# Even and odd halves in a Fourier-domain attention kernel, and row statistics on another engine

### Which function is being tuned?

```python
# x: (32, 2048, 1024); Wq, Wk, Wv: (1024, 1024); w_gate, w_up: (2816, 1024); w_down: (1024, 2816)
h = layernorm(x)                                   # no weights, eps 1e-5
q, k, v = h @ Wq.T, h @ Wk.T, h @ Wv.T
fk = rfft(k); fk = fk / (abs(fk) + 1e-8)
fq = rfft(q); fq = fq / (abs(fq) + 1e-8)
fkv = cumsum(fk * rfft(v), axis=sequence)
x = x + h + irfft(fkv * conj(fq), n=1024)
h = layernorm(x)
# fp4(a): blocks of 16, scale = max|a|/6, values rounded to the FP4 grid, times the scale
g = silu(fp4(h) @ fp4(w_gate).T) * (fp4(h) @ fp4(w_up).T)
out = x + fp4(g) @ fp4(w_down).T
```

### What was edited?

The table now has its frequencies ordered even first, then odd, and only 512 of its 1024 rows. Rows e and e+512 of a weight are added for the even frequencies and subtracted for the odd ones (`wfold`), and each half of the product needs 4 contraction blocks in place of 8. G16 is written back in the old order. The inverse makes the even part and the odd part of the first 512 outputs, 8 matmuls in all, and `x2` adds them with sign + and - to the two halves of the row in three operations; it also applies the first normalisation's residual, which GpSimd did in a pass of its own. The factor 2/1024 moves into the constant matrices of the running sum. The row's mean and variance come from two ScalarE passes with an accumulator (`lnsum`, `lnsq`) in place of VectorE's bn_stats. In the prologue the 8 weight blocks alternate with the last 8 folds, with a second set of buffers. The `carry` matmuls are issued one turn later, after the k projection.

```diff
+        def wfold(i):
+            ki, c = divmod(i, 4)
+            r = ki % 2
+            v.wait_ge(s_wf[i % 3], 16 * (i // 3 + 1))
...
+            v.tensor_tensor(We[r][:, c * D:(c + 1) * D], wf[i % 3][:, 0, :], wf[i % 3][:, 1, :],
+                            ALU.add).then_inc(s_we, 1)
+            v.tensor_tensor(Wo[r][:, c * D:(c + 1) * D], wf[i % 3][:, 0, :], wf[i % 3][:, 1, :],
+                            ALU.subtract).then_inc(s_wo, 1)
...
+        for j in range(NPRE):
+            wfold(4 + j)
+            wq_a(j)
+            wq_b(j)
...
-                for ec in range(8):
+                for c in range(4):
...
+                    table = by_half(F16b[:, c * D:(c + 1) * D])
+                    pe.matmul(PSA[n % 3][:, 0:512], we[:, c * D + dc * 128:c * D + (dc + 1) * 128],
+                              table[:, 0], start=(c == 0), stop=(c == 3))
+                    mm = pe.matmul(PSA[n % 3][:, 512:1024],
+                                   wo[:, c * D + dc * 128:c * D + (dc + 1) * 128],
+                                   table[:, 1], start=(c == 0), stop=(c == 3))
...
-            for kk in range(8):
-                for hh in range(2):
+
+            for hh, blocks in enumerate(((0, 1, 4, 5), (2, 3, 6, 7))):
+                for kk in blocks:
                     mm = pe.matmul(dst[:, hh * 512:(hh + 1) * 512], wT[r][:, kk, :],
-                                   A16[:, kk * D + hh * 512: kk * D + (hh + 1) * 512],
-                                   start=(kk == 0), stop=(kk == 7))
+                                   A16[:, kk * 512:(kk + 1) * 512],
+                                   start=(kk == blocks[0]), stop=(kk == blocks[3]))
...
             proj(i, "k", PSA[(4 * i) % 3], s_k)
+            if i >= 2:
+                carry(i - 2)
...
-            if i >= 1:
-                carry(i - 1)
...
     def x2(v, t):
         i = t % NXA
+        ev, od = inv_dst(t)[:, 0:512], inv_dst(t)[:, 512:1024]
+        x = x_sb[i]
+        x3 = x[:].rearrange("p (h n) -> p h n", h=2)
         v.wait_ge(s_inv, t + 1)
-        v.wait_ge(s_xa, t + 1)
-        v.scalar_tensor_tensor(x_sb[i][:], inv_dst(t)[:], INV_N2, x_sb[i][:], ALU.mult,
+        v.wait_ge(s_xln, t + 1)
+        v.wait_ge(s_rs, 4 * t + 4)
+        v.scalar_tensor_tensor(x3, x3, rp1[:, i:i + 1],
+                               ev.unsqueeze(1).broadcast_to((128, 2, 512)), ALU.mult,
                                ALU.add).then_inc(s_x2, 1)
+        v.wait_ge(s_x2, 3 * t + 1)
+        v.scalar_tensor_tensor(x[:, 0:512], x[:, 0:512], nmn[:, i:i + 1], od, ALU.add,
+                               ALU.add).then_inc(s_x2, 1)
+        v.scalar_tensor_tensor(x[:, 512:1024], x[:, 512:1024], nmn[:, i:i + 1], od, ALU.add,
+                               ALU.subtract).then_inc(s_x2, 1)
...
+        def ln_mean(t):
...
+            g.tensor_scalar(lneg[r][:], lsum[r][:], -1.0 / D, None, ALU.mult).then_inc(s_ln, 1)
...
-            g.wait_ge(s_rs, 4 * t + 4)
-            g.wait_ge(s_xln, t + 1)
-            g.tensor_scalar(x_sb[i][:], x_sb[i][:], rp1[:], nmn[:], ALU.mult,
-                            ALU.add).then_inc(s_xa, 1)
...
+        def lnsum(t):
+            r = t % 2
+            s.wait_ge(s_x[t % NXA], 16 * (t // NXA + 1))
             if t >= 2:
-                s.wait_ge(s_xlT[t % 2], 16 * (t // 2))
-            s.activation(xln[t % 2][:], x_sb[t % NXA][:], ACT.Identity, bias=nmn[:],
-                         scale=rsn[:]).then_inc(s_xln, 1)
+                s.wait_ge(s_xlT[r], 16 * (t // 2))
+                s.wait_ge(s_ln, t - 1)
+            s.activation(xln[r][:], x_sb[t % NXA][:], ACT.Identity,
+                         accum_out=lsum[r][:]).then_inc(s_ls, 1)
+
+        def lnsq(t):
+            r = t % 2
+            s.wait_ge(s_ln, t + 1)
+            s.wait_ge(s_ls, t + 1)
+            if t >= 2:
+                s.wait_ge(s_rs, 4 * (t - 1))
+            s.activation(xln[r][:], x_sb[t % NXA][:], ACT.Square, bias=lneg[r][:],
+                         accum_out=lsq[r][:]).then_inc(s_lq, 1)
...
             s.copy(fv[r][:], PSA[(4 * i + 2) % 3][:]).then_inc(s_ev, 1)
+            if i + 2 < NT:
+                lnsum(i + 2)
             u = uu[:, :, 0:513]
...
             s.activation(nn[:, :, 0:513], u, ACT.Exp, scale=-1.0).then_inc(s_ch, 1)
+            if i + 2 < NT:
+                lnsq(i + 2)
...
         for i in range(NT + 1):
             if i >= 3:
                 x2(v, i - 3)
-            if 1 <= i and i + 1 < NT:
-                lnstat(i + 1)
```

More of the change, by code:

```diff
@@ L31, in host_consts @@
         return _CONST_CACHE
[L32 to L36, removed]
+    e = np.arange(512, dtype=np.int64)
+    f = np.concatenate([np.arange(0, 512, 2), np.arange(1, 512, 2)]).astype(np.int64)
+    fc = np.concatenate([f, [512]])
+    mc = ((256 - np.outer(e, fc) + 512) % 1024) - 512
+    ms = ((-np.outer(e, f[1:]) + 512) % 1024) - 512
     mc[mc == -512] = 0
     ms[ms == -512] = 0
-    MF = np.concatenate([mc, ms[:, 1:512]], axis=1).astype(np.int16)
+    MF = np.concatenate([mc, ms], axis=1).astype(np.int16)
     t = np.arange(128)
-    U = (t[:, None] <= t[None, :]).astype(np.float16)
+    U = ((t[:, None] <= t[None, :]) * (2.0 / 1024.0)).astype(np.float16)
     _CONST_CACHE.update(MF=MF, U=U)
@@ L58, in build @@
     h_wd = nc.dram_tensor("wd", [D, DFF], F32, kind="ExternalInput").ap()
-    h_mf = nc.dram_tensor("mf", [D, D], I16, kind="ExternalInput").ap()
+    h_mf = nc.dram_tensor("mf", [D // 2, D], I16, kind="ExternalInput").ap()
     h_u = nc.dram_tensor("u", [128, 128], F16, kind="ExternalInput").ap()
@@ L77, in build @@
     NQ = 2
-    stats = SB("stats", [128, 12])
-    mv = SB("mv", [128, 2])
+    lsum = [SB(f"lsum_{r}", [128, 1]) for r in range(2)]
+    lneg = [SB(f"lneg_{r}", [128, 1]) for r in range(2)]
+    lsq = [SB(f"lsq_{r}", [128, 1]) for r in range(2)]
     vtmp = SB("vtmp", [128, 1])
     rsn = SB("rsn", [128, 1])
-    nmn = SB("nmn", [128, 1])
-    rp1 = SB("rp1", [128, 1])
+    nmn = SB("nmn", [128, NXA])
+    rp1 = SB("rp1", [128, NXA])
     qbm = SB("qbm", [128, 64])
     qinv = SB("qinv", [128, 64])
-    qsd = SB("qsd", [128, 64])
+    qsd = [SB(f"qsd_{r}", [128, 64]) for r in range(2)]
     st2 = [SB(f"st2_{r}", [128, 12]) for r in range(2)]
@@ L104, in build @@
         S1 = lambda n, s, d=F32: scope1.enter_context(nc.sbuf_tensor(n, s, d))
-        F16b = S1("f16b", [128, 8 * D], F16)
-        W16a = S1("w16a", [128, 8 * D], F16)
-        wraw = [S1(f"wraw_{i}", [128, D]) for i in range(3)]
+        F16b = S1("f16b", [128, 4 * D], F16)
+        We = [S1("we_0", [128, 4 * D], F16)]
+        Wo = [S1("wo_0", [128, 4 * D], F16)]
+        wf = [S1(f"wf_{i}", [128, 2, D]) for i in range(2)]
+        qnp = S1("qnp", [128, D], F16)
     WgT = SB("wgT", [128, 8 * DFF], F16)
@@ L112, in build @@
         G16 = {k: SA(f"g16_{k}", [128, 8 * D], F16) for k in "kqv"}
-        A16 = SA("a16", [128, 8 * D], F16)
+        A16 = SA("a16", [128, 8 * 512], F16)
+        wf.append(SA("wf_2", [128, 2, D]))
         x_sb = [SA(f"x_{i}", [128, D]) for i in range(NXA)]
@@ L123, in build @@
             SP_ = lambda n, s, d=F32: scopeP.enter_context(nc.sbuf_tensor(n, s, d))
-            W16b = SP_("w16b", [128, 8 * D], F16)
+            We.append(SP_("we_1", [128, 4 * D], F16))
+            Wo.append(SP_("wo_1", [128, 4 * D], F16))
             angb = [SP_(f"angb_{r}", [128, D]) for r in range(2)]
@@ L180, in build @@
     s_mf = [SEM(f"mf{i}") for i in range(4)]
-    s_wraw = [SEM(f"wraw{i}") for i in range(3)]
-    s_w16, s_gpe, s_g, s_r16 = map(SEM, ("w16", "gpe", "g", "r16"))
+    s_wf = [SEM(f"wf{i}") for i in range(3)]
+    s_we, s_wo, s_gpe, s_g, s_r16 = map(SEM, ("we", "wo", "gpe", "g", "r16"))
     s_aT = SEM("aT")
@@ L186, in build @@
     s_st = [SEM(f"st{i}") for i in range(NXA)]
-    s_bn, s_rs, s_xln, s_xa = map(SEM, ("bn", "rs", "xln", "xa"))
+    s_ls, s_ln, s_lq, s_rs, s_xln = map(SEM, ("ls", "ln", "lq", "rs", "xln"))
     s_xlT = [SEM(f"xlT{r}") for r in range(2)]
@@ L194, in build @@
     s_qz = SEM("qz")
+    s_qs = SEM("qs")
     s_qT = [SEM("qT0"), SEM("qT1")]
@@ L213, in bc, with by_half, qnb @@
         return ap.unsqueeze(2).broadcast_to((128, n, 16))
+    def by_half(ap):
+        return ap.rearrange("p (h g f) -> p g h f", h=2, g=2)
+    QZ, QM = 6, 4
+    def qnb(j):
+        return qnp if j < NPRE and j % 2 == 1 else qn
     def nst(j, r):
@@ L304, in xstore @@
     def xstore(g, t):
-        g.wait_ge(s_x2, t + 1)
+        g.wait_ge(s_x2, 3 * t + 3)
         g.dma_start(h_x2[row(t):row(t) + 128, :], x_sb[t % NXA][:]).then_inc(s_st[t % NXA], 16)
@@ L332, in xnorm @@
         else:
-            s.wait_ge(s_qz, 7 * NW)
+            s.wait_ge(s_qs, NW)
         s.activation(xf[:], xr[t % NX][:], ACT.Identity, bias=nm2[t % 2][:],
@@ L473, in gu @@
         if n < 2:
-            pe.wait_ge(s_x2, NT - 2 + n)
+            pe.wait_ge(s_x2, 3 * (NT - 2 + n))
         elif n == 2:
@@ L497, in down @@
             else:
```

(173 more changed lines are left out.)

### What did one profiled run look like?

One profiled execution on the slowest core, in us unless ns is written; L12 is line 12 of the kernel. 1 busy time (PEld: TensorE's weight loads), 2 busy tenths in 40 slices (PEclk: granted clock), 3 DMA queues, 4 the chain that ended last, 5 costly groups with the idle time before them and its releaser, 6 DMA issues.

```text
span 3003.9 us, 44152 instructions; the slowest of 8 cores (2992.3 to 3003.9 us)
## 1 busy us (share of the span) xinstructions
PE 2867.4 (95%) x13688; PEld 1339.2 (45%) x13688; DVE 2579.3 (86%) x3778; ACT 990.9 (33%) x1059; POOL 651.9 (22%) x787
## 2 busy tenths in 40 slices
PE   6789999999999996999999999999999999999998
PEld 2334444444444442444444444444444444444443
DVE  4589999999999966888888988888888988898885
ACT  3366666667666661111111111111111111111110
POOL 0255555555455540000000000000000000000000
PEclk9999999999999997999999999999999999999999
DMA  8667766667777755232222232322232232322321
GB/s 248 136 155 176 172 154 158 147 149 172 155 166 170 161 134 177 72 72 76 71 69 78 65 76 71 70 75 72 70 78 70 71 78 63 77 70 71 75 65 44
DMA packets 566057, 325.38 MB, mean 108 GB/s; under 512 B 519104, under 2 KB 519104, under 8 KB 564800
## 3 DMA queue, kind: packets, MB, share of 16 engines
q1 hardware_dynamic: 544944, 241.81, 37.2%
q0 software_dynamic: 19728, 78.65, 6.7%
q10 hardware_dynamic: 1152, 2.10, 0.2%
HBM read 127.96 MB, written 78.64 MB: 69 GB/s over the span
## 4 chain that ended last, share of the span: by engine, by line
PE 70%; DVE 8%; issue 8%; ACT 6%; POOL 5%; DMA 3%; SPq 0%; DVEq 0%; ACTq 0%; POOLq 0%
PE psd L501 20%; PE psa L480 20%; PE psa L483 20%; PE psa L902 7%; PE psa L938 2%; POOL uu L654 2%; ACT uu L728 1%; DVE qbm L221 1%; POOL q L663 1%; DVE w L832 1%; PE psa L891 1%; ACT uu L739 1%; ACT uu L737 1%; ACT uu L735 1%; ACT nn L743 1%
## 5 line engine op out<-in xcount | busy, mean ns | idle before, releaser
L480 PE MATMUL psa<-wgT,xqT 128*128 128x512 f16 (+1 forms) x3072 | 1088.7, 362 | 21.3 <-DVE hf L397 15.1
L483 PE MATMUL psa<-wuT_sb,xqT 128*128 128x512 f16 (+1 forms) x3072 | 1085.3, 362 | 0.0
L344 ACT ACTIVATE sil<-psa 128x512 f32<-128x512 f32 (+1 forms) x384 | 215.5, 562 | 1412.7 <-PE psa L483 1406.7
L501 PE MATMUL psd<-wdT_sb,hqT 128*128 128x512 f16 x2816 | 620.3, 380 | 4.8 <-DMA hqT<-hq 4.8
L480 PEld LDWEIGHTS psa<-wgT,xqT 128*128 128x128 f16 x3072 | 301.2, 98 | 339.6 <-issue 27.0
L483 PEld LDWEIGHTS psa<-wuT_sb,xqT 128*128 128x128 f16 x3072 | 301.2, 98 | 316.2 <-issue 3.6
L501 PEld LDWEIGHTS psd<-wdT_sb,hqT 128*128 128x128 f16 x2816 | 276.0, 98 | 325.5 <-issue 8.1
L311 POOL DMA_DIRECT2D out<-xr x64 | 39.7, 620 | 1236.6 <-DVE xr L418 1216.4
L397 DVE TENSOR_TENSOR hf<-sil,psa 128x512 f32<-128x512 f32 (+1 forms) x384 | 245.2, 638 | 45.9 <-ACT sil L344 45.6
L938 PE MATMUL psa<-a,wT 128*128 128x512 f16 x1008 | 229.5, 381 | 12.6 <-DMA wT<-w 12.6
L229 DVE TENSOR_TENSOR hn<-hf,hiv 128x1024 f16<-128x1024 f32 (+1 forms) x192 | 218.3, 1137 | 20.7 <-DVE hiv L227 0.9
(11 more groups left out here) (86 smaller groups left out, 3149.9 us busy)
## 6 DMA issues: line engine op xcount, KB each, us to landing
x<-x SPq DMA_DIRECT2D x64, 512.0 KB, 5.8
x2spill<-x POOLq DMA_DIRECT2D x64, 512.0 KB, 6.3
xr<-x2spill SPq DMA_DIRECT2D x64, 512.0 KB, 3.4
out<-xr POOLq DMA_DIRECT2D x64, 512.0 KB, 3.0
qraw<-wu SPq DMA_DIRECT2D x22, 512.0 KB, 4.9
qraw<-wg SPq DMA_DIRECT2D x22, 512.0 KB, 5.0
qraw<-wd SPq DMA_DIRECT2D x16, 512.0 KB, 4.9
wuT<-qT SPq DMA_DIRECT2D x22, 256.0 KB, 2.8
```

Source lines behind the costliest of these rows:

```text
L344: s.activation(sil[n % 3][:, 0:w], PSF(n)[:, 0:w], ACT.Silu).then_inc(s_sil, 1)
L480: pe.matmul(PSF(n)[:, 0:w], xqT[r][:, kk, :], WgT[:, kk * DFF + o: kk * DFF + o + w], start=(kk == 0), stop=(kk == 7))
L483: mm = pe.matmul(PSF(n)[:, 512:512 + w], xqT[r][:, kk, :], WuT[:, 8 * o + kk * w: 8 * o + (kk + 1) * w], start=(kk == 0), stop=(kk == 7))
L501: mm = pe.matmul(PSD[:, hh * 512:(hh + 1) * 512], hqT[r][:, gk, :], WdT[:, gk * D + hh * 512: gk * D + (hh + 1) * 512], start=(gk == 0), s ...
```

### How long did it take before?

| what | value |
|---|---|
| time, median of 3 runs | 3025.04 us (3024.07 to 3026.58) |
| profiled execution | 3005.43 us, span of its slowest core 3003.9 us |
| TensorE (PE) busy | 2867.4 us, 95% |
| VectorE (DVE) busy | 2579.3 us, 86% |
| ScalarE (ACT) busy | 990.9 us, 33% |
| GpSimd (POOL) busy | 651.9 us, 22% |

### What did the forecast say?

The prediction took VectorE to bound the loop at about 14.7 us a tile. From 3025 us it subtracted 38 us for the prologue and 27 us for the loop, giving 2960 us, range 2928 to 2996.

### Did it help?

Change in run time: -1.5%.

The changed kernel takes 2981.78 us, the median of its timed executions, beside 3025.81 us for the kernel before in the same comparison: a ratio of 0.9851, 95% interval 0.9828 to 0.9873, so some 44 us faster.

A forecast was written before the change was run, and what follows sets the result against it.

The forecast's parts named there:

- the prologue's term: Prologue, before the loop: halved products and blocks between folds, not waiting for GpSimd, gain 38 us.
- the loop's: Loop over 64 tiles: the turn falls from about 15.2 to about 14.7 us, some 27 us gained.
- VectorE, not TensorE, to set about 14.7 us: Loop: VectorE's work limits each tile at about 14.7 us, 0.4 to 0.5 us less over 64 tiles.
- TensorE's saving: Loop: the inverse loses 8 matmuls, about 1.74 us a tile, but VectorE is nearly as full.
- lengthens its ring to an estimated 13.9 us: Loop: one of two ScalarE passes of about 1.25 us lengthens ScalarE's ring to 13.9 us, just under the rest.
- nearly even: Loop, VectorE: loses two 0.68 us statistics and an aggregation; x2's 1.22 us becomes one such pass plus two of 0.65.
- should shorten VectorE operations that it held up: Loop: GpSimd's own pass over x goes, which should shorten VectorE operations it delayed; no size given.
- Tile 2 at about 125 us: Prologue: tile 2's projections start at about 125 us, not 162.84, VectorE having roughly 80 us of folds and blocks left.
- The way to the other side: Loop: second ScalarE pass and slowed GpSimd sums make about 16 us a tile, costing 50 us, ending at 3037; slower 0.07.

### Why the prediction came out as it did

The forecast was 2960 us (2928 to 2996) and faster; measured were 2981.8 us, beside 3025.8 us before. The sum was 38 us from the prologue and 27 us from the loop. The prologue gave 18 us at tile 1's squaring and 21 us at tile 2's start (means of the cores), the loop 26 us where the clock reads 1.00: the prologue's term was too large, and the loop's came out by luck, through another engine than the one forecast.

**What made the kernel faster.** Two things. First, the prologue: tile 1's squaring moved from 157.1 to 134.8 us on core 5, and by 18 us on the mean of the cores. The alternation of blocks and folds has no part in this: with the blocks after the folds the squaring came at 135.3 us (core 1). With one buffer besides, which is the order and the buffering of the kernel before, it came at 134.8 us; there the first block's scaling starts at 64.3 us in place of 87.6 us and the blocks take as long, so the gain lies ahead of the blocks. There the kernel before had 24.78 us of table products in its chain of waits, and the change halves the products; that these are what pays, and not the folds or GpSimd's dropped pass, is argued and not shown.

Second, in the loop, the row statistics left VectorE. With them put back, the rest of the change kept, the commonest turn is 15.57 us (mean 15.50 us), longer than the old mean of 15.32 us; with them on ScalarE it is 14.90 us (mean 14.89 us where the clock reads 1.00): 0.61 x 62 = 38 us between these two, of which 26 us remain against the kernel before (15.32 - 14.90 = 0.42 us, 62 times). So the rest of the change by itself made the loop slower. The statistics were not moved alone, with the old inverse and the old `x2`; whether the halved inverse, which needs `x2`'s three operations, costs more than it returns stays open.

The sum had no term for the clock. On core 3 of the changed kernel three stretches at 0.81 made the 62 turns 947.1 us; with the inverse issued twice, in an execution without such a stretch, they took 922.4 us on that core.

**"VectorE, not TensorE, to set about 14.7 us": half right.** TensorE's saving was rightly discounted: with the inverse's 8 matmuls issued twice the turn stayed at 14.90 us and the ratio to the kernel before at 0.9852 (0.9851 without), and only TensorE's wait for the normalised row shrank, from 21.9 to 0.6 us in 200. But VectorE does not set the turn. A ring of ScalarE and GpSimd does: square, GpSimd's sum, four passes, the second statistics pass, GpSimd's small operations, normalisation, copy of q, square: 14.90 us.

**ScalarE's second pass "lengthens its ring to an estimated 13.9 us": the step that was mis-sized.** The pass itself came as priced (1.13 us and 0.19 us for reading the accumulator, 1.25 forecast). What the estimate left out stands behind it: the statistics must go through GpSimd (0.20, 1.09 and 0.35 us, with waits between, some 2.3 us in all) before the normalisation, and ScalarE idles 1.5 us a turn there. The rows before the change already showed this wait (49.8 us over 32 tiles), but there it hung on VectorE's work; now it hangs on ScalarE's own pass and is part of its ring. The ring came out 1.0 us above the estimate and became the limit. That it did so at 14.90 us, close to the 14.7 us forecast for VectorE, is luck. VectorE's side was sized well: without both passes the turn was 14.61 us, through VectorE's last operation on x and GpSimd's store.

**VectorE loses the statistics and gains in `x2`, "nearly even": right in the operations.** x2 takes 1.275 + 0.747 + 0.741 = 2.76 us, where x2 and the statistics took 1.218 + 0.683 + 0.676 + 0.209 = 2.79 us (the last number is the aggregation).

**Dropping GpSimd's pass over x "should shorten VectorE operations that it held up": right.** Between 400 and 900 us an operation on half rows of the product with v (z) took 1.24 us in the 17 of 32 turns in which it overlapped that pass, 0.43 us in the others, and takes 0.43 us now; the scale of a weight block (qsd) went from 0.47 to 0.20 us. Another collision only moved, that with GpSimd's sum. The division of a weight block by its scale took 2.07 us on average (3.08 us where it met the sum) and takes 1.23 us now. But the sum now meets an addition of half rows (w), which took 0.42 us and takes 1.22 us on core 5 between 700 and 900 us. Whichever starts first is not held up: before the change, a division that started at 740.15 us, just ahead of the sum, took 1.23 us and the sum 3.40 us, and one that started at 755.22 us, behind it, took 3.07 us and the sum 2.35 us. The Trainium skill, SBUF — State Buffer, "SBUF: two separate sides", says that a VectorE operation with two inputs in SBUF and a GpSimd operation that reads SBUF hold a shared port pair as an exclusive lock, and that the one that starts first has it for the whole instruction; these numbers agree with it.

**"Tile 2 at about 125 us": the other mis-sized term, 38 us forecast, 21 measured (159.9 to 138.8 us on the mean of the cores; 162.84 to 140.02 us from the slowest core before to the slowest after).** The estimate added up VectorE's work, about 80 us, and that is what it was. But it had no waits in it: VectorE stood 20 us for the weight loads, whose issue SyncE held back while it waited 39 us in all for the blocks' transposes. The last fold ended at 97 us, and the products and tile 0 could only follow. Issuing the loads first and the blocks last did not help: the folds then ended at 61 us, but the blocks and the loads behind them held tile 2 to 137.8 us. What would bring tile 2 to 125 us no run shows.

**The way to the other side, ScalarE's ring as the limit at 16 us a turn,** named the right ring; it stopped at 14.90 us, as GpSimd's sum took 2.35 us and was not slowed by VectorE. Only where the clock reads 0.81 does the turn reach 15.75 us, and there TensorE, busy throughout, sets it.

### What carries over to other kernels?

When work moves to a less busy engine, price the ring it joins, not the engine's busy share: follow one tile from the new operation to the next thing that waits for it, small GpSimd operations and semaphore gaps included. Here ScalarE was busy 66% before and 82% after, less than TensorE (89%) and VectorE (90%), and still became the limit. To learn which part of a large change pays, put back or double one part each: a halved matmul count was worth nothing, and moving 1.6 us of statistics made the loop's gain.

### What did the runs show of the hardware?

The granted clock has a third reading here. In the changed kernel's profiled execution, cores 4 and 5 read 0.81 from about 500 to 650 us, neither 1.00 (2.4 GHz) nor 0.50 (1.2 GHz). On core 5 from 400 to 480 us the clock read 1.00, with TensorE busy 82 to 91% of each 10 us, and from 480 to 490 us 0.83 on average. Core 5, busy by engine:

```profile
505.00:640.00 135.00, 135.00 (x516) 55.91 (x515) 110.96 (x165) 106.74 (x113) 58.87 (x69) 0.81 0.66 149
```

TensorE is busy throughout and a turn of 60 matmuls takes 15.75 us, 0.2625 us each, where 16 took 3.45 us (0.216 us each) at full clock: for that stretch TensorE sets the turn, and 8 more matmuls would add an estimated 8 x 0.2625 = 2.1 us to it. The Trainium skill, TensorE: Matmul & The Clock Gate, "Seeing it yourself", describes a peak-current limiter at 13/16 of the clock. The value agrees (0.81 read, 13/16 is 0.8125). It also says that the whole die goes to it; in this trace pairs of cores do, each at its own times: cores 0 and 1 had one stretch (about 910 to 1070 us), cores 2 and 3 of the same die three (from about 350, 560 and 930 us). What starts and ends a stretch stays open.
